# Sparse graph attention: ordering half of the nodes by one-hot products, and moving weighing and the mean

### What is the reference?

```python
# x is (N, 256) and adj (N, N) with N = 4096, few ones in a row; H = 8 heads, KD = 64
adj = max(adjacency, eye)
keys, queries, values = einsum('nj,hjk->hnk', x, Wk / Wq / Wv)
atts = einsum('hqk,hmk->hqm', queries, keys) / KD ** 0.5
atts = softmax(atts - 1e16 * (1 - adj), axis=-1)
y = x + einsum('hqm,hmk,hko->qo', atts, values, Wo)
out = (y - mean(y)) / sqrt(var(y) + 1e-5)        # layer norm over the 256 columns
```

### What does the change do?

- The second group is ordered without DRAM: VectorE makes a one-hot matrix of the rank within a tile (`seat`) and spreads the lists over the 16 tiles (`sent`), and TensorE multiplies the two into a bank (`shelve`). GpSimd's 16 writes and the read of the second group are gone. The first group is ordered as before.
- Tiles with one slot (t = 0 and t = 31) have no query, score, softmax or weighing; their value goes straight to the sum.
- ScalarE weighs 37 slots of the tiles t < 28, with eight activations a slot, one per head; VectorE weighs the others, in pieces of up to four slots instead of three.
- The mean of the output rows is taken out of Wo in advance, and the x rows go through a centring matrix, so that the bank holds y minus its mean; ScalarE's norm has four steps on the bank instead of seven instructions by way of a copy.
- On the side: one adj tile more is packed by VectorE, x rows have four buffers and six turned copies, the results two banks, and the order of TensorE's and ScalarE's work in the loop is another.

```diff
-    BY_DVE = [16, 17, 18]
+    BY_DVE = [16, 17, 18, 19]
-    WEIGHED = 3
+    WEIGHED = 4
+    SHARE = [0 if t >= 28 or c < 2 else 4 if c == 12 else (c + 1) // 3 for t, c in enumerate(CAP)]
+    LISTED = CAPS[0] + 2
+    SEATED = 4
+    SENT = 2
...
+            pool.wait_ge(center_flat, 1)
+            for c in range(DC):
+                part = center[:, c, c * P:(c + 1) * P]
+                nc.gpsimd.affine_select(out=part, in_=part, compare_op=ALU.not_equal, fill=1.0 - 1.0 / D, base=0,
+                                        pattern=[[-1, P]], channel_multiplier=1).then_inc(center_ok, 1)
...
-                if t == ORDER_AT:
-                    write_order(1)
-                if t == ORDER_AT + 1:
-                    read_order(1)
...
+            def shelve(j):
+                pe.wait_ge(seats_ok, j * SENT // SEATED + 1)
+                pe.wait_ge(sents_ok, j + 1)
+                if j == 0:
+                    pe.wait_ge(keys_ok, T)
+                for i in range(SENT):
+                    n = j * SENT + i
+                    last = nc.tensor.matmul(shelved, seat[:, n // SEATED % 2, n % SEATED, :],
+                                            sent[:, j % 2, i, :, :].rearrange("p d c -> p (d c)"),
+                                            start=(n == 0), stop=(n == GT - 1))
+                last.then_inc(shelved_ps, 1)
...
                 for a in range(CAP[t]):
-                    if a % WEIGHED == 0:
+                    if a >= CAP[t] - SHARE[t]:
+                        pe.wait_ge(weighted_act, sum(SHARE[:t]) + a - (CAP[t] - SHARE[t]) + 1)
+                    elif asks(t) and a % WEIGHED == 0:
...
-                nc.tensor.matmul(banks[Y_PS][:, 0:D], ident[:], xq(t), start=True, stop=False)
+                for c in range(DC):
+                    nc.tensor.matmul(y_ps_of(t), x_turned(t)[:, c, :], center[:, c, :], start=(c == 0), stop=False)
...
                 if v == SORT_AT:
                     places(1)
-                if v:
-                    accumulate(v - 1)
-                if late_tile(v) is not None:
-                    pack(late_tile(v))
+                    for j in range(GT // SENT):
+                        shelve(j)
                 if v + 2 < T:
                     query(v + 2)
                 if v + 3 < T:
                     turned(v + 3)
+                if late_tile(v) is not None:
+                    pack(late_tile(v))
+                if v:
+                    accumulate(v - 1)
                 if v:
                     project_sum(v - 1)
...
+            def weigh(t):
+                v = gathered(t)
+                if SHARE[t]:
+                    act.wait_ge(probs, nth(t) + 1)
+                for a in range(CAP[t] - SHARE[t], CAP[t]):
+                    for h in range(H):
+                        part = v[:, a, HK + h * KD:HK + (h + 1) * KD]
+                        last = nc.scalar.activation(part, part, ACT.Copy, scale=pr[:, t % SIDES, a, h:h + 1])
+                    last.then_inc(weighted_act, 1)
...
+            def norm(t):
...
+                nc.scalar.activation(joined_sb[:, r, :], y, ACT.Square, accum_out=squares[:, q, :]).then_inc(squares_ok, 1)
                 act.wait_ge(squares_ok, t + 1)
+                nc.scalar.activation(lnv[:, q, :], squares[:, q, :], ACT.Ln, scale=1.0 / D, bias=eps[:, 0:1]).then_inc(ln_ok, 1)
                 act.wait_ge(ln_ok, t + 1)
+                nc.scalar.activation(rs4[:, q, :], lnv[:, q, :], ACT.Exp, scale=-0.5).then_inc(rs_ok, 1)
                 act.wait_ge(rs_ok, t + 1)
+                nc.scalar.activation(joined_sb[:, r, :], y, ACT.Copy, scale=rs4[:, q, 0:1]).then_inc(normed, 1)
...
             for v in range(T + 2):
                 if v < T:
                     weights(v)
-                if v >= 2:
-                    join(v - 2)
+                if 1 <= v <= T:
+                    weigh(v - 1)
+                if v + 3 < T:
+                    turned(v + 3)
                 if 1 <= v <= T:
                     copies(v - 1)
-                if v + 3 < T:
-                    turned(v + 3)
                 if v >= 2:
                     norm(v - 2)
...
+            def send_to_places():
...
+                for j in range(GT // SENT):
+                    n = j * SENT
+                    if n % SEATED == 0:
...
+                        nc.vector.tensor_tensor(seat[:, n // SEATED % 2], spot[:, n:n + SEATED].unsqueeze(2).to_broadcast([P, SEATED, P]),
+                                                which[:].unsqueeze(1).to_broadcast([P, SEATED, P]), ALU.is_equal).then_inc(seats_ok, 1)
...
+                    for i in range(n, n + SENT):
+                        last = nc.vector.tensor_tensor(sent[:, j % 2, i - n],
+                                                       rec[:, GT + i, 0:LISTED].unsqueeze(1).to_broadcast([P, GT, LISTED]),
+                                                       on_shelf[:, i, :].unsqueeze(2).to_broadcast([P, GT, LISTED]), ALU.mult)
+                    last.then_inc(sents_ok, 1)
...
+            nc.vector.tensor_reduce(wo_mean[:], wo_sb[:], AX.X, ALU.add).then_inc(wo_summed, 1)
...
+            nc.vector.tensor_tensor(wo_sb[:], wo_sb[:], wo_mean[:].unsqueeze(2).to_broadcast([P, HC, D]), ALU.add).then_inc(wo_ok, 1)
...
             for v in range(T + 1):
                 if v == SORT_AT:
                     find_places(1)
-                if v == LISTS_AT:
-                    lists(1)
+                    send_to_places()
                 if v < T:
                     score(v)
+                if v == SORT_AT:
+                    lists(1)
```

More of the change, by code:

```diff
@@ L98, in graph_attention_resnorm_kernel @@
     PLACES_AT = 19
-    LISTS_AFTER = 20
+    LISTS_AFTER = 19
     WEIGHTS_AT = 12
     SORT_AT = 9
-    ORDER_AT = 11
-    LISTS_AT = 12
+    LISTED = CAPS[0] + 2
+    SEATED = 4
+    SENT = 2
     HALF = N // 2
     kv = nc.dram_tensor("kv_table", (N, 2 * HK), fp32, kind="Internal").ap()
-    order = nc.dram_tensor("order_table", (N, 1 + NEAR), i32, kind="Internal").ap()
+    order = nc.dram_tensor("order_table", (GT * P, 1 + NEAR), i32, kind="Internal").ap()
     ctx = ExitStack()
@@ L153, in graph_attention_resnorm_kernel @@
         rank = sb("rank", [P, T], i32)
-        srt = sb("srt", [P, T, 1 + NEAR], i32)
+        srt = sb("srt", [P, GT, 1 + NEAR], i32)
+        which = sb("which", [P, P])
+        spot = sb("spot", [P, GT], i32)
+        shelf = sb("shelf", [P, GT], i32)
+        on_shelf = sb("on_shelf", [P, GT, GT])
         near = sb("near", [P, T, 1 + NEAR], i32)
@@ L232, in graph_attention_resnorm_kernel @@
         order_in = sem("order_in")
+        which_ok = sem("which_ok")
+        spots_ok = sem("spots_ok")
+        seats_ok = sem("seats_ok")
+        sents_ok = sem("sents_ok")
+        shelved_ps = sem("shelved_ps")
+        shelved_ok = sem("shelved_ok")
         wo_in = sem("wo_in")
@@ L259, in graph_attention_resnorm_kernel @@
         weighted = sem("weighted")
+        weighted_act = sem("weighted_act")
         oT_copied = sem("oT_copied")
         y_ps = sem("y_ps")
+        center_flat = sem("center_flat")
+        center_ok = sem("center_ok")
+        wo_summed = sem("wo_summed")
+        wo_ok = sem("wo_ok")
         bad_ok = sem("bad_ok")
@@ L288, in graph_attention_resnorm_kernel @@
         kv_in = [sem(f"kv_in{i}") for i in range(RING)]
-        xq_in = [sem(f"xq_in{i}") for i in range(RING)]
+        xq_in = [sem(f"xq_in{i}") for i in range(SIDES)]
         given = [sem(f"given{i}") for i in range(RESULTS)]
@@ L333, in graph_attention_resnorm_kernel @@
         kv_v = kv.rearrange("(t p) c -> t p c", p=P)
-        order_g = order.rearrange("(g i p) c -> g p i c", i=GT, p=P)
+        order_v = order.rearrange("(i p) c -> p i c", p=P)
         kv_h = kv.rearrange("(t p) (g k) -> p t g k", p=P, k=KD)
@@ L339, in xq, with x_turned, xq_ps_of, y_ps_of @@
         def xq(t):
-            u = t % RING
-            return row_x[:, u, :] if u < SIDES else later_x[:, u - SIDES, :]
+            return row_x[:, t % SIDES, :]
+        def x_turned(t):
+            u = t % KEPT
+            if u < 2:
+                return xT[:, u, :, :]
+            return later_x[:, u - 2, :].rearrange("p (c q) -> p c q", c=DC)
+        def xq_ps_of(t):
+            return banks[XQ_PS][:, 0:D]
+        def y_ps_of(t):
+            return banks[Y_PS[t % 2]][:, 0:D]
+        def pack_bank(t):
+            return PACK if t >= FIRST_LATE else PACK + BY_PE.index(t) % 2
+        def x_landed(engine, t):
+            engine.wait_ge(xq_in[t % SIDES], (t // SIDES + 1) * 16)
         def gathered(t):
             return arena[:, ROOM[t][0]:ROOM[t][0] + CAP[t], :]
+        def asks(t):
+            return CAP[t] > 1
+        def nth(t):
+            return sum(asks(i) for i in range(t))
+        def pieces(t):
+            return sum(-(-CAP[i] // PIECE) for i in range(t) if asks(i))
         def weighings(t):
-            return sum(-(-CAP[i] // WEIGHED) for i in range(t))
```

(80 more changed lines are left out.)

103 lines of the change are left out of this document (60 added, 43 removed).

### What did one profiled run look like?

The page is one execution under the profiler, slowest core; times in us unless marked ns, Lnnn a source line. Parts: engine busy times, 40 slices in busy tenths (PEclk is TensorE's granted clock), DMA queues, the critical chain, the costliest instruction groups (busy, mean ns, idle before and its releaser), DMA issues. The chain is left out here.

```text
span 515.4 us, 5415 instructions
## 1 busy us (share of the span) xinstructions
PE 396.8 (77%) x1544; PEld 228.9 (44%) x1555; DVE 331.0 (64%) x809; ACT 164.9 (32%) x481; POOL 243.1 (47%) x243
## 2 busy tenths in 40 slices
PE   5789999859999959688599319597795984299970
PEld 2233334314444413354457117375574662177660
DVE  2016151501876076957997999699896974999930
ACT  2222222212344300132235203434464450224680
POOL 3000000000174007775067778788777777787320
PEclk9999999979999979998899759978998896679996
DMA  9999999999999999999986403887678784757010
GB/s 283 381 414 404 414 410 410 346 393 408 402 376 406 391 415 395 387 407 405 407 322 238 159 7 113 259 269 255 220 233 279 245 295 168 248 188 243 27 39 15
DMA packets 55119, 150.46 MB, mean 292 GB/s; under 512 B 14942, under 2 KB 20062, under 8 KB 55088
## 3 DMA queue, kind: packets, MB, share of 16 engines
q1 hardware_dynamic: 25376, 69.35, 34.9%
q0 software_dynamic: 20640, 59.90, 34.0%
q10 hardware_dynamic: 9072, 20.84, 10.5%
HBM read 137.64 MB, written 21.25 MB: 308 GB/s over the span
## 5 line engine op out<-in xcount | busy, mean ns | idle before, releaser
L496 POOL DMA_INDIRECT arena<-kv_table,near x114 | 125.8, 1104 | 51.0 <-issue 33.9
L576 PE MATMUL bank<-w,xT 128*128 128x512 f32 x256 | 116.9, 601 | 2.0 <-DMA w<-in_L_gnn_Wks_dram 2.0
L629 PE MATMUL bank<-ident,arena 128*128 128x128 f32 x456 | 64.5, 300 | 58.5 <-DVE arena L1096 58.4
L922 DVE MAX8 keys<-bank 128x8 int32<-128x128 f32 x116 | 25.8, 286 | 108.6 <-PE bank L555 108.6
L629 PEld LDWEIGHTS bank<-ident,arena 128*128 128x128 f32 x456 | 58.4, 156 | 65.6 <-issue 61.1
L552 PE MATMUL bank<-arena,digit 128*128 128x512 bf16 x221 | 59.9, 414 | 24.9 <-POOL arena L452 14.4
L1050 DVE TENSOR_TENSOR row<-arena,bank 128x1024 f32<-128x1024 f32 (+5 forms) x34 | 65.8, 1936 | 19.0 <-DMA arena<-kv_table,near 15.9
L614 PE MATMUL bank<-w,xT 128*128 128x512 f32 x128 | 67.0, 649 | 3.3 <-DVE lg L1081 2.3
L576 PEld LDWEIGHTS bank<-w,xT 128*128 128x128 f32 x256 | 46.9, 193 | 49.9 <-issue 49.4
L1096 DVE TENSOR_TENSOR arena<-arena,pr 128x1536 f32<-128x1536 f32 (+2 forms) x48 | 67.0, 1423 | 1.1
L1053 DVE TENSOR_REDUCE lg<-row 128x16 f32<-128x1024 f32 (+5 forms) x34 | 66.0, 1941 | 1.2
(11 more groups left out here) (92 smaller groups left out, 355.0 us busy)
## 6 DMA issues: line engine op xcount, KB each, us to landing
arena<-in_adj_dram SPq DMA_DIRECT2D x128, 512.0 KB, 17.4
kv_table<-row ACTq DMA_DIRECT2D x32, 512.0 KB, 7.2
row_x<-in_x_dram ACTq DMA_DIRECT2D x31, 128.0 KB, 6.9
arena<-kv_table,near POOLq DMA_INDIRECT x114, 5.5
w<-in_L_gnn_Wks_dram SPq DMA_DIRECT2D x2, 256.0 KB, 4.4
w<-in_L_gnn_Wvs_dram SPq DMA_DIRECT2D x2, 256.0 KB, 5.5
w<-in_L_gnn_Wqs_dram SPq DMA_DIRECT2D x2, 256.0 KB, 18.4
wo_sb<-in_L_gnn_Wo_dram SPq DMA_DIRECT2D x1, 512.0 KB, 8.8
```

The source lines that it names most:

```text
L496: nc.gpsimd.indirect_dma_start(gathered(t)[:, a, :], None, kv[:, :], bass.IndirectOffsetOnAxis(ap=near[:, place, 1 + a:2 + a], axis=0), bo ...
L576: last = nc.tensor.matmul(banks[KV + 2 * (n % 2) + j][:], xT[:, n % 2, c, :], w[:, c, j * HK:(j + 1) * HK], start=(c == 0), stop=(c == DC ...
L629: last = nc.tensor.matmul(banks[OT_PS[t % 2]][:, k * P:(k + 1) * P], v[:, a, HK + k * P:HK + (k + 1) * P], ident[:], start=(a == 0 and k = ...
```

### What were the times without the change?

| what | before |
|---|---|
| time, median of 3 runs | 517.18 us |
| lowest, highest | 517.07, 523.03 us |
| the profiled execution: time, span | 517.16 us, 515.4 us |
| TensorE busy | 396.8 us (77%) |
| VectorE busy | 331.0 us (64%) |
| GpSimd busy | 243.1 us (47%) |
| ScalarE busy | 164.9 us (32%) |

### Did it help?

The kernel now needs 4.0% less time.

The changed kernel took 498.8 us (median of 4 runs, 496.63 to 500.36), beside 519.2 us for the kernel before in the same measurement: a ratio of 0.960, 95% interval 0.952 to 0.967. The profiled execution has a span of 496.3 us.

The account below looks back on a forecast made before the run. It took VectorE and GpSimd, both working almost without a break in the second half, to bound the kernel. Terms -20 -16 -5 +11 +8 = -22, about 4 more from the norm: 517 - 26 = 491; predicted 490 us, range 476 to 505.

Parts of the forecast that it names:

- GpSimd's queue stops near 452: Second half: without 16 order writes and one read, GpSimd's queue loses some 22 us and stops near 452 instead of 474.10.
- the one-hot work at 11 us: VectorE, second group: four 512-wide compares, sixteen 224-wide products and small ones add about 11 us.
- Most of VectorE's waits for gathers should go.: Second half: VectorE waits for gathers GpSimd issued late; most of these waits, about 20 us, should go.
- 16 us of weighing handed over.: VectorE behind 291 us: 29 of the 37 slots handed over, at about 0.58 us each, save some 16 us.
- ScalarE pays 2.4 us a slot and takes back 8 us.: Eight activations cost ScalarE some 2.4 us a slot; a two-neighbour tile needs about 6 us, taking back perhaps 8 us.
- 5 us from the one-slot tile and 4 us from the shorter norm at the end.: End of run: last one-slot tile without scores saves about 5 us, shorter norm after the last product about 4 more.

### Why was the prediction right, and where its sizes were off?

The forecast was 490 us, between 476 and 505, and faster; 498.8 us was measured. The direction and the main mechanism, GpSimd's queue relieved of the order writes, were right, and the gain was smaller than forecast: 27 us by the forecast, 20 us by the medians, 18.2 us from last store to last store in the two traces. That the forecast came so near is in part luck, since some of its errors cancel (see the end of this section).

**The main cause.** The second group's 16 order writes and their read left GpSimd's queue, and that queue sets when the gathers of the second group's 12-slot tile land. From the second group's ranks, which VectorE finds at about 291 us, to the start of that tile's scores the kernel took 144.6 us before and 131.0 us after. With the DRAM order put back into the changed kernel it took 146.0 us, and the kernel as a whole was only 1% faster than before. With the one-hot order alone in the kernel before it took 135.1 us. Behind that tile another 4.9 us were gained; 3.4 us of these were lost again when VectorE weighed every slot.

**"GpSimd's queue stops near 452", 22 us earlier: the term that was mis-sized.** Its last gather came at 460.76 instead of 472.78, 12 us earlier. About 9 us were given back as a new wait for room in the gather buffers, 7.82 and 1.21 us. About 5 us more went because the queue stood four issues farther back when the ranks came; in the run with the one-hot order alone, where it did not, that time was wait for room as well (13.67 us). Against that, the issues that both kernels have between the ranks and the 12-slot tile got some 3.5 us shorter in all, as VectorE weighs less. The wait has this cause: the one-hot work was put in front of tile 9's scores on VectorE, so tile 8 was weighed and summed that much later, and the gathers of tile 14 go where tile 8 lay. The forecast had the one-hot work at 11 us (measured 9.7 us), but booked it on VectorE, beside the queue. With the one-hot work done twice GpSimd's wait was 17.22 us and the tile came 11 us later.

**"Most of VectorE's waits for gathers should go."** Few of them went. The lines view has them at the end of the line of the score products, 290 to 516 us of the kernel before:

```profile
L1050 DVE TENSOR_TENSOR row<-arena,bank 128x1024 f32<-128x1024 f32 (+5 forms) x25 | 51.7, 2070 | 19.0 <-DMA arena<-kv_table,near 15.9 <-issue 3.0
```

That is 15.9 us for gathers and 3.0 us without a named cause; after the change it is 11.8 us, and the 7.23 us in front of the 12-slot tile stayed to the hundredth. Twelve gathers at 1.3 us apart take 15.6 us whenever they begin, so a VectorE that is faster waits again.

**"16 us of weighing handed over."** As busy time that is what the lines show, 53.8 us to 36.9 us. Not all of it shows as time, since ahead of the 12-slot tile a VectorE with less to do waits for GpSimd instead. With VectorE weighing every slot in the changed kernel and ScalarE none, the kernel lost 10.2 us after the ranks: 3.4 us behind that tile as plain VectorE time, and 6.8 us before it, where VectorE still had 7.27 us to wait and GpSimd's issues, held up by the weighings, took 7.1 us more. In that run VectorE's pieces are of up to four slots and not of three as before, and a part of the 7.1 us may come from that; no run separates it. The two halves of the change also need each other: the order alone gave 9.5 us after the ranks, everything but the order 4.0 us, and both together 18.5 us. With everything but the order, the four issues by which the queue stands back at the ranks delay the 12-slot tile; with the one-hot order they fall into a wait for room that is there anyway, and what stays of VectorE's lighter load are the shorter issues.

**"ScalarE pays 2.4 us a slot and takes back 8 us."** A slot's eight activations took 2.00 us in the changed kernel, 334 ns each with overlap. The Trainium skill, page "ScalarE: Activation LUTs", section "What ACT_TABLE_LOAD costs", gives 186 ns + 0.833 ns per element for an activation, 93 ns more for a pointer operand and an overlap of 93 ns for back-to-back ones. An estimate from these figures for 64 elements is 332 ns, and 239 ns from one to the next; the trace agrees with 334 ns, and with 238 ns from one to the next ((2.00 - 0.334) / 7). VectorE waited on ScalarE's exponents 0.7 us in all between the ranks and the end, before and after, and TensorE's sums waited 0.4 us for ScalarE's weighing, so ScalarE did not become the pace and the 8 us did not come.

**"5 us from the one-slot tile and 4 us from the shorter norm at the end."** Of the first some 0.8 us came: from the weighing of tile 29 to that of tile 30, between which the last tile's scores lay, VectorE took 3.92 us before and 3.17 us after. Of the second nothing is left. From the start of the last three-slot weighing to the last store the kernel took 12.47 us before and 12.70 us after. The timeline of TensorE at the end of the changed kernel says why:

```profile
474.37 1.97 PE L714 MATMUL bank<-wo_sb,oT_sb 128*128 128x256 f32 x8
476.17 1.47 PE L698 MATMUL bank<-ident,arena 128*128 128x128 f32 x12
477.48 1.03 PE L711 MATMUL bank<-center,xT 128*128 128x256 f32 x4
478.35 1.97 PE L714 MATMUL bank<-wo_sb,oT_sb 128*128 128x256 f32 x8
480.15 0.60 PE L698 MATMUL bank<-ident,arena 128*128 128x128 f32 x4
480.59 1.03 PE L711 MATMUL bank<-center,xT 128*128 128x256 f32 x4
481.45 1.97 PE L714 MATMUL bank<-wo_sb,oT_sb 128*128 128x256 f32 x8
```

There the tiles follow each other on TensorE, about 4 us for a three-slot tile: the sum, the centring, the projection. Tile 30 was weighed by 474.33, but its sum starts at 476.17, behind tile 29's projection. The one-slot tile saves VectorE's work, which was not last even before: there that tile was weighed by 494.78, and its sum started at 496.93, behind tile 30's projection. The norm behind the last product is shorter, from 2.97 us (500.19 to 503.16) to 1.57 us (483.42 to 484.99), but the centring products took 1.03 us a tile where the addition of x took 0.60 us, and tile 30 had to wait for TensorE. The 4.9 us that were gained behind the 12-slot tile were gained earlier, mainly in VectorE's weighing of tiles 24 to 27 (13.77 us before, 9.23 us after).

In sum, in the forecast's own terms: 20 us of waits that should go were about 7 (19.0 to 11.8 us, the unnamed 3.0 us with them); 16 us of weighing were 16.9; the 11 us of one-hot work were 9.7; the 9 us at the end were about 0.5, and the 8 us that ScalarE would take back did not come. One term was missing, VectorE's 3.7 us of waiting for the lists out of DRAM, which went. That makes a gain of about 18.6 us, beside the 18.2 us between the two last stores. Some 21 us of forecast gain did not come; against that, 9 us of forecast cost did not come either, and 4.6 us of gain had been left out or put too low. So the forecast's nearness is partly luck.

### What carries over to other kernels?

Work taken off the queue that is last does pay, but where it is moved decides how much: put on another engine in front of what frees the queue's buffers, it comes back as the queue's wait for room. Savings on two engines that wait for each other are not simply added; ask at each stretch which one is last, and whether the other one's lighter load only becomes waiting. At the end of a pipeline look at the engine that works through the last tiles one after the other, here TensorE, before giving a price to savings elsewhere.

### What did the runs show of the hardware?

VectorE's weighing stretches GpSimd's issue of indirect DMAs. In the changed kernel, VectorE and then GpSimd:

```profile
369.73 1.76 DVE L1224 TENSOR_TENSOR arena<-arena,pr 128x1536 f32<-128x1536 f32 x1
```

```profile
370.34 2.01 POOL L547 DMA_INDIRECT arena<-kv_table,near  x1 [0.31 <-issue]
372.65 0.99 POOL L547 DMA_INDIRECT arena<-kv_table,near  x1 [0.30 <-issue]
```

The issue ends 0.86 us after the weighing does (372.35 and 371.49), and takes 2.01 us where one that meets no weighing takes 0.99. It is not VectorE being busy as such, nor the length of its instruction: the score products, which read one operand from SBUF and one from a bank and write as wide as they read, and the reductions behind them, which read one from SBUF, are up to 3.35 us long too, and issues that met those of 1.75 us and more, and no weighing, took 0.96 to 1.04 us in the changed kernel. In the kernel before, between the ranks of the second group and its 12-slot tile, the 30 issues that met a weighing took 1.43 us in the mean and up to 2.5 us, the other 70 took 0.99 us.

Two runs with spare VectorE instructions of 0.69 us set one and two SBUF sources side by side. With one source in SBUF, issues that started 0.00 to 0.53 us into the instruction took 0.96 to 1.04 us; with two, one that started 0.13 us into it took 1.44 us, one at 0.31 us 1.28 us, and one at 0.51 us 1.06 us, each ending some 0.9 us after the instruction. So short ones cost little and long ones much.

The Trainium skill, page "SBUF — State Buffer", section "Who interferes with whom", says that a VectorE instruction with two SBUF inputs contends with a GpSimd instruction that reads SBUF, through the read interface that they share. The trace agrees for the weighings and for the spare two-source instructions, whose operands all lie in SBUF. A queue of indirect DMAs that GpSimd issues is therefore slowed by long two-source work on VectorE, and moving some of that work to ScalarE helped the queue as well as VectorE here.
